# Second attention of a two-layer transformer: a second score product with keys on partitions, and row maxima that join the query stack

## The diff under test

The score product with queries on partitions stays, but only the row maximum is taken from it. GpSimd splits the maximum into three bfloat16 parts (`split_peaks`), TensorE turns these (`turn_peaks`), ScalarE saves them and sends them by a transfer into rows 72 to 74 of the query stack, opposite rows of -1 in the key stack. Three groups later a second product with keys on partitions gives the scores less the maximum (`turned_scores`), and ScalarE takes its exponential straight into the operand of `sum_values1`. The stack is filled by group in eight places instead of by batch row in two.

```diff
+SLOTS1 = 8
+PEAKS = PARTS * JH
+LAG = 3
...
+        pt1 = [pt_sb[:].rearrange("p a b k n -> p (a b) k n"), e_sb[:].rearrange("p a (b k) n -> p (a b) k n", k=KT)]
...
+        ps_pkT = ps[0:PEAKS, 6, SEQ:2 * SEQ]
+        def back(h, p, n):
+            return h + (p - n) // 2, (p - n) % 2
...
 # SyncE
-            sp.wait_ge(stack_zeroed, 2 * RING)
+            sp.wait_ge(ey_done, EXPERTS)
+            sp.wait_ge(setup_dve, 4)
+            sp.dma_start(stack[STACK:STACK + PARTS, SLOTS1 * JH:2 * SLOTS1 * JH, :],
+                         minus_b[:].unsqueeze(1).to_broadcast([PARTS, SLOTS1 * JH, SEQ])).then_inc(minus_in, 16)
...
                     sp.wait_ge(parts_out, 16 * 2 * PARTS * (b + 1))
-                    if b >= 2:
-                        sp.wait_ge(scores_done[1], 2 * GROUPS * (b - 1))
-                    if b:
-                        sp.wait_ge(stack_in, 16 * 4 * b)
...
+                    for g in range(GROUPS):
+                        it = b * GROUPS + g
+                        if it >= SLOTS1:
+                            sp.wait_ge(st_done, JH * (it - SLOTS1 + 1))
+                        if it >= 2:
+                            sp.wait_ge(stack_in[it % 2], 16 * 4 * (it // 2))
+                        row = it % SLOTS1 * JH
+                        ts = slice(g * JH * SEQ, (g + 1) * JH * SEQ)
+                        for a in range(PARTS):
+                            sp.dma_start(stack[a * STACK // PARTS:(a + 1) * STACK // PARTS, row:row + JH, :],
+                                         parts_d[b, 0, a, :, ts].unsqueeze(0).to_broadcast([PARTS, HD, JH * SEQ])).then_inc(stack_in[it % 2], 16)
+                        row += SLOTS1 * JH
+                        sp.dma_start(stack[0:STACK, row:row + JH, :],
+                                     parts_d[b, 1, :, :, ts].rearrange("a d n -> (a d) n").unsqueeze(0).to_broadcast([PARTS, PARTS * HD, JH * SEQ]))\
+                            .then_inc(stack_in[it % 2], 16)
...
 # GpSimd
+            def split_peaks(h, p):
...
+                nc.gpsimd.tensor_tensor(pk[:, p, 0], peaks, zeros, ALU.add).then_inc(pk_step, 1)
...
+                nc.gpsimd.tensor_tensor(pk_left[:], peaks, pk[:, p, 0], ALU.subtract).then_inc(pk_step, 1)
...
+                nc.gpsimd.tensor_tensor(pk[:, p, 1], pk_left[:], zeros, ALU.add).then_inc(pk_step, 1)
...
+                nc.gpsimd.tensor_tensor(pk[:, p, 2], pk_left[:], pk[:, p, 1], ALU.subtract).then_inc(pk_done, 1)
...
 # ScalarE
-            def exps(it, hp):
...
+            def exps(h, p):
+                it = 2 * h + p
+                if since(h, p, 2):
+                    act.wait_ge(pv_done[1], it - 1)
+                for j in range(JH):
+                    act.wait_ge(st_done, JH * it + j + 1)
+                    nc.scalar.activation(pt1[p][:, j].rearrange("p a n -> p (a n)"), ps[:, 4 + j % 2, :], ACT.Exp, scale=SCALE)\
+                        .then_inc(pt_done[1], 1)
...
+                nc.scalar.activation(pkT[:, p, :], ps_pkT, ACT.Copy).then_inc(pkT_saved, 1)
...
+                act.dma_start(stack[STACK:STACK + PARTS, bass.ds(row, JH), :], pkT[:, p, :]).then_inc(pk_in[p], 16)
...
+                def step(h, p):
+                    s, k, v = back(h, p, LAG), back(h, p, 1), back(h, p, LAG + 1)
...
+                        exps(*s)
...
+                        save_pkT(*k)
+                        send_pkT(*k)
...
+                        save_ot(1, 2 * v[0] + v[1])
...
 # TensorE
+            def turned_scores(h, p, hp):
+                it = 2 * h + p
+                if hp == 0:
+                    pe.wait_ge(pk_in[p], 16 * (h + 1))
+                for jj in range(2):
+                    j = 2 * hp + jj
+                    if hp or since(h, p, 1):
+                        pe.wait_ge(pt_done[1], JH * it + j - 1)
+                    q, k = stacked(h, p, j, STACK + PARTS)
+                    for kt in range(KT):
+                        mm = nc.tensor.matmul(ps[:, 4 + jj, kt * SEQ:(kt + 1) * SEQ], k[:, kt * P:(kt + 1) * P], q, start=True, stop=True)
+                    mm.then_inc(st_done, 1)
...
-            def turn(it, hp):
...
+                def step(h, p):
+                    s, k, v, t = back(h, p, LAG), back(h, p, 1), back(h, p, LAG + 1), back(h, p, LAG + 2)
+                    for hp in range(2):
+                        if live(s[0]):
+                            turned_scores(*s, hp)
+                        if live(h):
+                            scores1(h, p, hp)
+                    if live(k[0]):
+                        turn_peaks(*k)
+                    if live(v[0]):
+                        sum_values1(*v)
+                    if live(t[0]):
+                        turn_back(1, 2 * t[0] + t[1])
...
 # VectorE
-                dve.wait_ge(max_done, 2 * it + hp + 1)
-                nc.vector.tensor_scalar(negm[:, hp, :], row_max[:, :, hp], -SCALE, None, ALU.mult).then_inc(neg_done, 1)
+                nc.vector.tensor_reduce(row_max[:, p, hp], ps_scores(hp), AX_X, ALU.max).then_inc(max_done, 1)
...
-            def save_pt(it, hp):
...
-                if e >= RING + 2:
-                    clear_slot(e - 2)
```

More of the change, by code:

```diff
@@ L190, in build @@
         ff_done, added = sem("ff_done"), sem("added")
-        part_made, left_made, parts_out, stack_zeroed, stack_in = (sem(n) for n in (
-            "part_made", "left_made", "parts_out", "stack_zeroed", "stack_in"))
+        part_made, left_made, parts_out = (sem(n) for n in ("part_made", "left_made", "parts_out"))
+        stack_in, pk_in, minus_in = pair("stack_in"), pair("pk_in"), sem("minus_in")
         stored = sem("stored")
@@ L222, in build, with live, since @@
         ps_o = ps[:, 6, 0:SEQ]
+        ps_pkT = ps[0:PEAKS, 6, SEQ:2 * SEQ]
         ps_ctx = ps[:, 7, 0:SEQ]
+        def back(h, p, n):
+            return h + (p - n) // 2, (p - n) % 2
+        def live(h):
+            return not isinstance(h, int) or 0 <= h < ITERS // 2
+        def since(h, p, n):
+            return not isinstance(h, int) or 2 * h + p >= n
         def staggered(a, b):
@@ L445, in serve1 @@
                 pool.wait_ge(v_saved[1], TILES)
-                stage_v(1, first)
-                done = 2
+                pool.wait_ge(setup_dve, 2)
+                def step(h, p):
+                    if since(h, p, LAG):
+                        stage_v(1, 2 * h + p - LAG)
+                    split_peaks(h, p)
+                step(0, 0)
+                step(0, 1)
                 for c in range(1, CHUNKS):
+                    start = (c - 1) * ITERS // CHUNKS + 2
                     for a in range(PARTS):
[L452 to L455, removed]
+                        step((start + a) // 2, (start + a) % 2)
+                        if a < PARTS - 1:
+                            leave(c, a)
+                    step(start // 2 + 1, 1)
                     for t in range(c - 1, CHUNKS if c == CHUNKS - 1 else c):
                         add_bias(2, t, bo_b[1])
[L458 to L461, removed]
+                    with pool.Fori(start // 2 + 2, ITERS // 2 if c == CHUNKS - 1 else start // 2 + 4) as h:
+                        step(h, 0)
+                        step(h, 1)
+                for it in range(ITERS - LAG, ITERS):
+                    stage_v(1, it)
             rstd(0, 0)
@@ L551, in walk, with save_pkT, send_pkT @@
                         save_hidden(c)
-            def exps(it, hp):
[L555 to L562, removed]
+            def exps(h, p):
+                it = 2 * h + p
+                if since(h, p, 2):
+                    act.wait_ge(pv_done[1], it - 1)
[3 more added lines that the diff above has]
+                        .then_inc(pt_done[1], 1)
+            def save_pkT(h, p):
+                it = 2 * h + p
+                act.wait_ge(peaks_T, it + 1)
+                if since(h, p, LAG):
+                    act.wait_ge(pv_done[1], it - LAG + 1)
+                nc.scalar.activation(pkT[:, p, :], ps_pkT, ACT.Copy).then_inc(pkT_saved, 1)
+            def send_pkT(h, p):
+                it = 2 * h + p
+                row = h % (SLOTS1 // 2) * (2 * JH) + p * JH
+                act.wait_ge(pkT_saved, it + 1)
+                act.dma_start(stack[STACK:STACK + PARTS, bass.ds(row, JH), :], pkT[:, p, :]).then_inc(pk_in[p], 16)
             def save_scores(it, hp):
@@ L617, in attention0 @@
                 save_ot(0, ITERS - 1)
-            def save_pt(it, hp):
[L621 to L625, removed]
             def save_ot(L, it):
-                act.wait_ge(pv_done[L], 2 * it + 2)
+                act.wait_ge(pv_done[L], it + 1 if L else 2 * it + 2)
                 if it is not first:
@@ L636, in attention1, with last @@
             def attention1():
[L637 to L648, removed]
+                def step(h, p):
[7 more added lines that the diff above has]
+                        save_ot(1, 2 * v[0] + v[1])
+                def last(it):
+                    step(it // 2, it % 2)
```

(180 more changed lines are left out.)

59 lines of the change are left out of this document (31 added, 28 removed).

## The program it belongs to

```python
x = x + attention0(layernorm(x))     # top-27 attention, 16 heads of 8
x = x + moe(layernorm(x))            # 16 experts, capacity 160
x = x + attention1(layernorm(x))     # the change acts here
x = x + mlp(layernorm(x))
# x: (8, 256, 128) float32

def attention1(x):
    q, k, v = heads(x @ Wq.T + bq), heads(x @ Wk.T + bk), heads(x @ Wv.T + bv)
    q, k = rope(q), rope(k)                                  # (8, 16, 256, 8)
    p = softmax(einsum('bhqd,bhkd->bhqk', q, k) / sqrt(8))
    return merge(einsum('bhqk,bhkd->bhqd', p, v)) @ Wo.T + bo
```

## The kernel as it stood

| what | value |
|---|---|
| time, median of 3 runs | 1103.77 us (1103.54 to 1104.02) |
| span of the profiled execution | 1102.7 us |
| PE, DVE, ACT, POOL busy over the span | 814.6, 911.6, 352.1, 558.4 us |
| row maximum of a half (L1171), mean | 1219 ns |
| exponential of one head's half of the queries (L561), mean | 500 ns |

### One profiled run, no edit

One profiled execution on the slowest core, in us unless ns is written; L12 is line 12 of the kernel. 1 busy time (PEld: TensorE's weight loads), 2 busy tenths in 40 slices (PEclk: granted clock), 3 DMA queues, 4 the chain that ended last, 5 costly groups with the idle time before them and its releaser, 6 DMA issues.

```text
span 1102.7 us, 17906 instructions
## 1 busy us (share of the span) xinstructions
PE 814.6 (74%) x4768; PEld 611.0 (55%) x4768; DVE 911.6 (83%) x3310; ACT 352.1 (32%) x695; POOL 558.4 (51%) x547
## 2 busy tenths in 40 slices
PE   4686867868777878776877786608744779999987
PEld 2465656647555656565666565408722445656655
DVE  4999999999999999999999999413556667787762
ACT  1121222212221222221222222102213667788731
POOL 3666766766766766667667576053177112020020
PEclk9698887888887888887888888858968799999999
DMA  9100000000000000000000000006311111221001
GB/s 274 52 1 0 0 0 0 0 1 1 1 0 0 0 0 1 1 0 0 0 0 1 1 0 1 1 38 165 86 37 59 61 64 60 78 72 65 0 1 38
DMA packets 31528, 31.96 MB, mean 29 GB/s; under 512 B 3456, under 2 KB 27136, under 8 KB 30336
## 3 DMA queue, kind: packets, MB, share of 16 engines
q1 hardware_dynamic: 29184, 25.20, 7.2%
q0 software_dynamic: 2304, 6.29, 1.9%
HBM read 23.62 MB, written 7.86 MB: 29 GB/s over the span
## 4 chain that ended last, share of the span: by engine, by line
DVE 57%; PE 28%; issue 4%; DMA 4%; POOL 3%; ACT 2%; SPq 1%; DVEq 1%; ACTq 0%; POOLq 0%
DVE top L1152 26%; DVE rest L1163 25%; PE ps L852 6%; PE ps L882 6%; PE ps L901 5%; DMA ring<-parts_d 3%; PE ps L1040 2%; PE ps L1049 2%; PE ps L911 1%; POOL dispatched L471 1%; PE ps L802 1%; POOL xn_all L483 1%; PE ps L789 1%; DVE xn_all L1115 1%; ACT s_sb L569 1%
## 5 line engine op out<-in xcount | busy, mean ns | idle before, releaser
L247 POOL TENSOR_SCALAR mask<-s_sb,top,peak 128x256 f32<-128x256 f32 x252 | 304.9, 1223 | 224.0 <-DVE top L1152 209.9
L1152 DVE MAX8 top<-rest 128x8 f32<-128x256 f32 x768 | 267.4, 408 | 0.0
L1163 DVE MATCH_REPLACE8 rest<-top,rest 128x256 f32<-128x256 f32 x512 | 203.2, 406 | 0.0
L569 ACT ACTIVATE s_sb<-ps 128x1024 f32<-128x1024 f32 x64 | 65.6, 1025 | 359.1 <-PE ps L852 314.2
L852 PE MATMUL ps<-qk_all,q_st 128*128 (+1 forms) x512 | 172.0, 495 | 4.4 <-POOL q_st L358 1.2
L866 PE MATMUL ps<-qk_all,k_st 128*128 (+1 forms) x512 | 160.1, 396 | 11.3 <-POOL mask L247 11.2
L869 PEld LDWEIGHTS ps<-neg_ident,mask 128*128 128x128 f32 x1024 | 158.6, 195 | 14.9
L869 PE MATMUL ps<-neg_ident,mask 128*128 128x128 f32 x1024 | 158.3, 278 | 0.0
L852 PEld LDWEIGHTS ps<-qk_all,q_st 128*128 128x128 f32 x512 | 122.1, 251 | 45.5 <-issue 24.6
L911 PE MATMUL ps<-ident,ot_sb 128*128 128x128 f32 x128 | 32.8, 347 | 140.3 <-DVE xn_all L1187 139.8
L901 PE MATMUL ps<-pt_sb,v_st 128*32 128x256 f32 x1024 | 135.2, 387 | 1.3 <-POOL v_st L392 0.5
(11 more groups left out here) (122 smaller groups left out, 1004.2 us busy)
## 6 DMA issues: line engine op xcount, KB each, us to landing
ring<-parts_d SPq DMA_DIRECT2D x24, 192.0 KB
ring<-parts_d SPq DMA_DIRECT2D x8, 576.0 KB
ring<-in_w SPq DMA_DIRECT2D x16, 256.0 KB, 5.5
ring<-in_w POOLq DMA_DIRECT2D x16, 256.0 KB, 3.9
parts_d<-hT SPq DMA_DIRECT2D x48, 64.0 KB, 2.5
dispatched<-zero_rows SPq DMA_DIRECT2D x1, 1280.0 KB, 9.3
xg<-dispatched SPq DMA_DIRECT2D x4, 320.0 KB, 4.9
expert_out<-y_sb SPq DMA_DIRECT2D x16, 80.0 KB, 2.5
```

Of the source, the lines that this page charges most:

```text
L247: engine.tensor_scalar(mask[:, hp, u, :], s_sb[:, hp, u, :], top[:, hp, u, TOPU - 1:TOPU], peak[:, hp, u:u + 1], ALU.is_lt, ALU.add).then_ ...
L569: nc.scalar.activation(s_sb[:, hp], ps_scores0, ACT.Copy).then_inc(scores_saved, 1)
L1152: nc.vector.max(top[:, hp, u, 8 * r:8 * r + 8], src[:, u, :]).then_inc(tops_done if last else top_step, 1)
L1163: nc.vector.match_replace(rest[:, u, :], top[:, hp, u, 8 * r:8 * r + 8], src[:, u, :], NEG).then_inc(top_step, 1)
```

## On the chip

New time over old: 1.0208, so slower.

The changed kernel takes 1127.11 us (median; 1126.85 to 1128.03) against 1103.89 us for the kernel before beside it: ratio 1.0208, 95% interval 1.0194 to 1.0223, so 2.1% slower. The profiled execution has a span of 1124.6 us against 1102.7 us. Times and ratios are those of fast runs; only the kernel with the filled gap had slow ones, two of eight, with which its median would be 1114.91 us instead of 1113.24.

A forecast was written before the change was run, and what follows sets the result against it. The matmul engine was taken to set the pace in the second attention. Groups 17, earlier start 8 and stall 7.6, less 5 for the drain, gave 28 us: 1076 us, range 1064 to 1098 us.

The forecast's parts named there:

- The allowance for ScalarE: Second attention: a score product waits for the exponential two heads before it, about 0.6 us each; 0.4 us per group allowed.
- the 17 us: Second attention: gain over 32 groups at 0.5 us each, a group taking 4.8 us instead of 5.34.
- The work taken from TensorE: Second attention, per group: sixteen float transposes go (2.36 us), a second score product (1.31) and small transpose (0.1) come; 0.95 less.
- the 4.4 of the prediction: Second attention: 4.4 us per group after 0.95 us less matmul-engine work, before 0.4 us for waits on exponentials.
- The clock: Second attention: a matmul engine that waits more is granted a lower clock, as 0.50 when idle; chance of slower overall 0.11.
- The transfers: Stack transfers, second attention: if quarter-size pieces allow a group only every 6.3 us, kernel about 1117 us; slower overall 0.11.
- The start and the stall: Second attention begins near 850 instead of 858.6, 8 us gained; the 7.6 us stall before the ninth group goes.
- The drain: Second attention: the deeper pipeline drains longer, about 5 us back.

## Afterwards

### Why the prediction was wrong

A gain of 28 us was forecast, 1076 us; the kernel took 1127.11 us, 2.1% slower than the 1103.89 before it, outside the range of 1064 to 1098.

**The main cause** is a wait in ScalarE's program that the prediction passed over. `save_pkT` saves the turned maxima only once the values product of the same step is done, because the two share a PSUM bank. ScalarE works in order, so the save (0.38 us), the issue of its transfer (0.76 us), the save of the output and the gaps between them, 2.0 us together, come after the values product and before the next exponential, and TensorE stands until that exponential is done. The two engines take turns where they were meant to overlap. With the maxima in another bank and that one wait gone, the kernel took 1092.62 us instead of 1127.11, 0.9885 of the kernel before, and a group 5.77 us instead of 6.74. Part of that is TensorE's granted clock, which rose from 0.66 to 0.81 with it; where the clock is alike, the groups without the wait are 0.5 to 0.8 us shorter. With the wait kept and only the issue of the transfer moved to GpSimd it took 1106.36 us, as long as the kernel before.

**The allowance for ScalarE** was the step that failed. The prediction gave 0.4 us a group for a score product waiting on the exponential two heads before it, and counted only the exponentials, 0.6 us each. It looked at how long ScalarE works, not at what it must do between the event that frees it and the exponential that TensorE needs. A group was to become 0.54 us shorter (the 17 us are 32 x 0.54; the 0.5 that stands there would give 16). In the mean it became 1.14 us longer, 6.74 us over 27 groups against 5.60 over 21 before; the 5.34 us that the forecast began from is a group beside which ScalarE makes no part of a later batch row. Of the 1.68 us between forecast and outcome, 0.97 went with the wait and 0.50 more with TensorE's loop written out.

**The work taken from TensorE** was mis-sized. Sixteen transposes, 2.36 us, did go. But the price of a score product was taken from busy time, 1.31 us a group for the one there was, and a second was to cost the same. In the changed loop every four of these matmuls are 0.87 us apart at full clock, where the old product had 0.53: four such sets cost 3.5 us, against 1.06 us for the two before. Both loops compute their stack rows between the matmuls, 1.6 and 1.5 register instructions each; that the old one hid them under its longer float products is likely, but not tested. So TensorE's own work hardly fell: with the wait gone, the four groups that lie wholly at full clock take 4.96 to 5.47 us, against 5.34 before. With the loop written out the register instructions are gone, the sets are 0.44 us apart, undisturbed groups take 3.8 to 4.3 us, near the 4.4 of the prediction, and the kernel takes 1080.74 us, 0.9768 of the kernel before.

**The clock** was named as a way to a slower end, with too little weight. It fell from 0.99 to 0.66 of full speed in the steady part, and the values product, 1.07 us at full clock, took 1.9 us and more in most groups. In part it is a consequence: with that one wait gone the clock was 0.81; why it stayed below 0.99 was not settled. Filling TensorE's gap with eight useless matmuls a group raised it to 0.79 and shortened the kernel to 1113.24 us, so the clock makes the loss larger; it does not explain it alone, since groups at like clock are shorter without the wait. The Trainium skill, "TensorE: Matmul & The Clock Gate", section "What's actually happening", says that TensorE's clock is gated down by default and released by activity; the trace agrees (0.99 at 98% busy, 0.66 at 85%).

**The transfers**, the strongest rival in the prediction, were not the cause: TensorE waited 0.4 us for them after 876 us. They are next in line. With the wait gone and TensorE's loop written out, its weight loads waited 17.7 us for them between 880 and 1010 us. The Trainium skill, "DMA: Bandwidth & Descriptors", section "Why a DMA increments its semaphore by 16 and not by 1", says that a transfer uses the largest number of engines up to 16 that divides the slowest dimension of both sides; here three copies stand on one side and 24 or 72 rows on the other, which makes three engines. The trace of the kernel before agrees: a DMA share of 0.18 of 16 engines, 2.9 of them, from 850 to 860 us, while only stack transfers ran.

**The start and the stall** were right: the stage began 7.9 us earlier (8 forecast; it began at 850.77 us, and at 845.95 to 851.49 in the other kernels that stack by group), and the stall of 7.6 us before the ninth group was gone. But the first groups now wait for their own transfers, 3.96, 1.66 and 3.94 us before the second, third and fifth, 9.6 us together, which the prediction put at nothing and which is more than the stall.

**The drain** was put at 5 us and cost 10: from the start of the last matmul of the score product with queries on partitions to the start of the first MLP product it is 1082.05 - 1057.2 = 24.8 us instead of 1058.27 - 1043.6 = 14.7 us.

### What to carry to other kernels

When work is taken off the busiest engine by handing it in more steps to an in-order neighbour, follow one full turn of the loop through both programs, every wait with it, those for the reuse of a buffer or a bank too: a wait for something late, placed ahead of something urgent, costs more than the work that was saved. A small transfer issued by a computing engine costs that engine's issue time at its place in the order, 0.76 us here. And take the price of a matmul from start to start in the loop in which it will stand, not from busy time elsewhere.

### What the runs showed of the hardware

Four bfloat16 matmuls of 256 columns with stack rows computed in the loop are 0.87 us apart at full clock where several such sets follow one another, and 0.44 us with constant rows; in the kernel before, with rows computed as well but longer float products between the sets, they were 0.53 us apart. ScalarE is held 0.76 us by the issue of a 6 KB transfer. The clock did not follow the busy share alone: with TensorE busy about 90% of 876 to 1020 us it was 0.81 in one kernel and 0.92 (89%) in the one whose second product used 128 rows instead of 75; that the rows are the reason was not settled.
